# Graph attention and expert layer: indices written by ScalarE, semaphore increments in place of small additions on GpSimd, gathers issued two chunks at a time

**Profile.** One profiled execution on the slowest core, in us unless ns is written; L12 is line 12 of the kernel. 1 busy time (PEld: TensorE's weight loads), 2 busy tenths in 40 slices (PEclk: granted clock), 3 DMA queues, 4 the chain that ended last, 5 costly groups with the idle time before them and its releaser, 6 DMA issues.

```text
span 4447.2 us, 58888 instructions
## 1 busy us (share of the span) xinstructions
PE 2482.2 (56%) x9759; PEld 1711.3 (38%) x9760; DVE 2400.1 (54%) x6769; ACT 970.9 (22%) x2520; POOL 2612.0 (59%) x3371
## 2 busy tenths in 40 slices
PE   1366663266662771566776577676662374518881
PEld 1255552255552220244444344444431131416661
DVE  7755558755555000577777777777774004410005
ACT  1000000000000110345444444544441010002220
POOL 6177775177774445477777777777774451054441
PEclk9655555555555675565556755656665555559995
DMA  1000000000004112355555555555556212012222
GB/s 45 11 2 2 2 2 1 14 2 2 2 2 132 42 36 45 77 134 137 136 136 135 134 135 134 137 135 136 135 134 221 79 31 68 26 40 72 74 91 91
DMA packets 296924, 330.14 MB, mean 74 GB/s; under 512 B 187609, under 2 KB 242445, under 8 KB 294213
## 3 DMA queue, kind: packets, MB, share of 16 engines
q0 software_dynamic: 103296, 244.56, 20.0%
q1 hardware_dynamic: 193606, 85.35, 7.4%
HBM read 293.62 MB, written 47.65 MB: 77 GB/s over the span
## 4 chain that ended last, share of the span: by engine, by line
PE 18%; issue 14%; DVE 11%; POOL 9%; DMA 8%; DVEq 5%; ACT 2%; POOLq 1%; ACTq 0%; SPq 0%
PE bank L981 6%; POOL arena L640 4%; DMA rows_g<-rows_in,idx_in 3%; PE bank L934 2%; DVE arena L1410 2%; DVE arena L1413 2%; PE bank L972 2%; DVE arena L1432 2%; PE bank L1066 1%; PE bank L1057 1%; PE bank L932 1%; DMA arena<-kv,arena 1%; POOL acc L663 1%; DMA rows_g<-agg_rows,idx_in 1%; POOL qs_rows L628 1%
## 5 line engine op out<-in xcount | busy, mean ns | idle before, releaser
L640 POOL DMA_INDIRECT arena<-kv,arena x896 | 1000.8, 1117 | 310.0 <-issue 288.9
L981 PE MATMUL bank<-arena,con 128*128 128x260 f32 x1776 | 763.5, 603 | 483.8 <-DVE arena L1432 391.6
L564 POOL DMA_INDIRECT ell<-arena x800 | 794.3, 993 | 224.3 <-issue 166.6
L981 PEld LDWEIGHTS bank<-arena,con 128*128 128x128 f32 x1776 | 507.1, 299 | 748.9 <-issue 361.4
L887 PE MATMUL bank<-acc,arena 128*128 (+1 forms) x1600 | 379.8, 390 | 399.5 <-DVE arena L1159 399.5
L538 POOL TENSOR_TENSOR hold_in<-hold_in 128x1 f32<-128x1 f32 x712 | 169.6, 238 | 657.4 <-DVE signal_cell L1645 210.4
L887 PEld LDWEIGHTS bank<-acc,arena 128*128 128x128 f32 x1600 | 356.4, 328 | 452.0 <-issue 443.5
L972 PE MATMUL bank<-arena 40*128 40x384 f32 x476 | 293.7, 758 | 14.9 <-DVE arena L1381 14.6
L1410 DVE TENSOR_TENSOR arena<-arena 128x896 f32<-128x896 f32 x222 | 243.6, 1097 | 74.4 <-DVE arena L1405 73.1
L1413 DVE TENSOR_REDUCE arena<-arena 128x16 f32<-128x896 f32 x222 | 241.6, 1088 | 27.0
L1655 DVE TENSOR_SCALAR rows_o<-bank,arena 128x256 f32<-128x256 f32 x60 | 29.0, 484 | 412.6 <-PE bank L1066 372.8
(11 more groups left out here) (292 smaller groups left out, 4788.0 us busy)
## 6 DMA issues: line engine op xcount, KB each, us to landing
arena<-in_ew_dram SPq DMA_DIRECT2D x16, 1026.0 KB, 5.1
arena<-kv,arena POOLq DMA_INDIRECT x896, 3.4
ell<-arena POOLq DMA_INDIRECT x800, 2.1
arena<-in_Wa_dram SPq DMA_DIRECT2D x4, 2432.0 KB, 21.8
acc_rows<-acc SPq DMA_DIRECT2D x1, 6500.0 KB, 22.7
arena<-picked SPq DMA_DIRECT2D x2, 3200.0 KB, 16.3
arena<-in_Wk_dram SPq DMA_DIRECT2D x2, 1824.0 KB
arena<-in_Wv_dram SPq DMA_DIRECT2D x2, 1824.0 KB
```

The source lines that it names most:

```text
L564: pool.indirect_dma_start(out=ell, out_offset=bass.IndirectOffsetOnAxis(ap=slot[:, b, c:c + 1], axis=0), in_=stage[:, b, c, :], in_offset= ...
L640: pool.indirect_dma_start(out=rows[:, j * C + c, :], out_offset=None, in_=kv, in_offset=bass.IndirectOffsetOnAxis(ap=idx[j][:, c:c + 1], a ...
L981: last = pe.matmul(bank[b][:, 0:PVW], ident, pv[b][:, c, :], start=(c == 0), stop=(c == C - 1))
```

**Timings so far.**

- time, median of 3: 4444.35 us (4442.18 to 4453.42)
- span of the profiled execution: 4447.2 us
- POOL busy: 2612.0 us (59%)
- PE busy: 2482.2 us (56%)
- DVE busy: 2400.1 us (54%)
- ACT busy: 970.9 us (22%)
- chain that ended last: PE 18%, issue 14%, DVE 11%, POOL 9%, DMA 8%, DVEq 5%

**Reference program.**

```python
K = typed_linear(x, Wk, bk, node_type)
Q = typed_linear(x, Wq, bq, node_type)
V = typed_linear(x, Wv, bv, node_type)
e0, e1, e2 = (time_emb(edge_attr[:, i], w_time, b_time) for i in range(3))
att, v = edge_msgs(K[row], Q[col], V[row], e1, e2)
att_i, v_i = edge_msgs(K[col], Q[row], V[col], e2, e1)
att = seg_softmax(att, col, n)
att_i = seg_softmax(att_i, row, n)
agg = segment_sum([v * att, e0], col) + segment_sum([v_i * att_i, e0], row)
o = typed_linear(concatenate([agg, agg]), Wa, ba, node_type)
```

**Modification.** Each `hold` becomes `issue`, one semaphore increment on POOL that stands behind the same waits. In the attention the copy of the indices moves from POOL to ScalarE: `indices(g + 4, j)` runs in `embed_rows(g, j)`, behind its wait for the landed rows and ahead of its copies. POOL waits once for two chunks and then issues their eight DMAs; it waits for the later of the two buffers (`4 * h + j - 1` in place of `4 * h + j - 2` for the first of them). VectorE waits for the last index copies at the end.

```diff
@@ -530,17 +530,14 @@
 
         @block.gpsimd
         def _(pool):
-            pool.memset(hold_cells[:, :], 0.0).then_inc(S["s_hold"], 1)
-
-            def hold(n):
-
-                pool.wait_ge(S["s_hold"], n)
-                pool.tensor_tensor(hold_cells[:, 0:1], hold_cells[:, 1:2], hold_cells[:, 2:3], ALU.add).then_inc(S["s_hold"], 1)
+            def issue():
+
+                pool.sem_inc(S["s_issue"], 1)
 
 
             pool.wait_ge(S["s_order"], 1)
             pool.wait_ge(S["s_full"], 16)
-            hold(1)
+            issue()
             for t in range(TILES):
                 pool.indirect_dma_start(
                     out=order, out_offset=bass.IndirectOffsetOnAxis(ap=place_i[:, t:t + 1], axis=0),
...
@@ -555,17 +552,17 @@
                 pool.wait_ge(S["s_start"], l + 1)
                 hi = pool.value_load(fills_i[0:1, 2 * l + 1:2 * l + 2], min_val=1, max_val=GMAX // 16)
                 pool.wait_ge(S["s_fill"], 16 * hi)
-                hold(2 + l * (UNITS + 1))
+                issue()
                 with pool.Fori(0, UNITS // 2, 1) as i:
                     for b in range(2):
                         pool.wait_ge(S["s_slot"], 2 * i + b + 1 + l * UNITS)
-                        hold(2 * i + b + 3 + l * (UNITS + 1))
+                        issue()
                         for c in range(4):
                             pool.indirect_dma_start(
                                 out=ell, out_offset=bass.IndirectOffsetOnAxis(ap=slot[:, b, c:c + 1], axis=0),
                                 in_=stage[:, b, c, :], in_offset=None, bounds_check=GMAX * C * P - 1,
                                 oob_is_err=False).then_inc(s_sc[b], 16)
-            def by_type(sems, table_in, table_out, width, held, pairs, source_in, source_out, last_out, given=0):
+            def by_type(sems, table_in, table_out, width, pairs, source_in, source_out, last_out, given=0):
 
 
 
@@ -576,7 +573,7 @@
                         pool.wait_ge(sems["turned"], j - 1)
                     pool.tensor_copy(idx_in[b][:, :], source_in(j)).then_inc(sems["idx_in"], 1)
                     pool.wait_ge(sems["idx_in"], j + 1)
-                    hold(held(j))
+                    issue()
                     pool.indirect_dma_start(
                         out=rows_g[b][:, :], out_offset=None, in_=table_in,
                         in_offset=bass.IndirectOffsetOnAxis(ap=idx_in[b][:, 0:1], axis=0),
@@ -588,7 +585,7 @@
                     pool.tensor_copy(idx_out[b][:, :], source_out(j)).then_inc(sems["idx_out"], 1)
                     pool.wait_ge(sems["idx_out"], j + 1)
                     pool.wait_ge(sems["out"], j + 1 + given)
-                    hold(held(j + 2) + 1)
+                    issue()
                     pool.indirect_dma_start(
                         out=table_out, out_offset=bass.IndirectOffsetOnAxis(ap=idx_out[b][:, 0:1], axis=0),
                         in_=rows_o[b][:, 0:width], in_offset=None, bounds_check=last_out,
@@ -606,36 +603,25 @@
                 for b in range(2):
                     pool.wait_ge(sems[f"in{b}"], 16 * (pairs + 1))
                     pool.wait_ge(sems[f"put{b}"], 16 * pairs)
-                hold(held(2 * pairs + 2))
-
-            def held_from(base):
-
-                return lambda j: base + j if isinstance(j, int) and j < 2 else base + 2 * j - 2
-
+                issue()
 
             pool.wait_ge(S["s_full"], 32)
             pool.wait_ge(S["s_rin"], 16)
             pool.wait_ge(S["s_kvz"], 16 * 5)
-            HELD2 = 2 + 2 * (UNITS + 1)
             total = chunk_total(pool)
             node = lambda j: node_of[:, bass.ds(j, 1)]
-            by_type(passes[0], rows_in, kv, ROW, held_from(HELD2), pairs, node, node, TILES * P)
+            by_type(passes[0], rows_in, kv, ROW, pairs, node, node, TILES * P)
 
 
             pool.wait_ge(S["s_qs"], 32)
-            hold(HELD2 + 4 * pairs + 3)
+            issue()
             for b in range(BLOCKS):
                 pool.indirect_dma_start(
                     out=qs_rows, out_offset=bass.IndirectOffsetOnAxis(ap=order_i[:, b:b + 1], axis=0),
                     in_=qs[:, b % TILES, :], in_offset=None).then_inc(S["s_qput"], 16)
-            HELD = HELD2 + 4 * pairs + 4
-
-            def gather(g, j):
-                pool.wait_ge(S["s_payw"], 16 * (g // WIN + 1))
-                pool.tensor_copy(idx[j], payw_i[:, bass.ds((g % (RING * WIN)) * C, C), 0:1]
-                                 .rearrange("p c o -> p (c o)")).then_inc(S["s_idx"], 1)
-                pool.wait_ge(S["s_idx"], g + 1)
-                hold(g + HELD)
+
+            def gather(j):
+
                 for c in range(C):
                     pool.indirect_dma_start(
                         out=rows[:, j * C + c, :], out_offset=None, in_=kv,
@@ -644,32 +630,35 @@
             for j in range(4):
                 if j == 3:
                     pool.wait_ge(S["s_pvd"], 1)
-                gather(j, j)
+                pool.wait_ge(S["s_idx"], j + 1)
+                issue()
+                gather(j)
             rounds = (total + 5) // 4
             with pool.Fori(1, rounds, 1) as h:
-                for j in range(4):
-
-                    pool.wait_ge(S["s_pvd"], 4 * h + j - 2)
-                    pool.wait_ge(s_g[j], 16 * C * h)
-                    gather(4 * h + j, j)
+                for j in (0, 2):
+
+                    pool.wait_ge(S["s_pvd"], 4 * h + j - 1)
+                    pool.wait_ge(S["s_idx"], 4 * h + j + 2)
+                    issue()
+                    gather(j)
+                    gather(j + 1)
             for j in range(4):
                 pool.wait_ge(s_g[j], 16 * C * rounds)
-            hold(HELD + 4 * rounds)
-            pool.memset(hold_cells[:, 3:4], 0.0).then_inc(S["s_pool3"], 1)
+            issue()
+            pool.memset(done_cell[:, :], 0.0).then_inc(S["s_pool3"], 1)
 
             pool.wait_ge(S["s_accw"], 16)
-            hold(HELD + 4 * rounds + 1)
+            issue()
             for b in range(BLOCKS):
                 pool.indirect_dma_start(
                     out=acc_all[:, b, :], out_offset=None, in_=acc_rows,
                     in_offset=bass.IndirectOffsetOnAxis(ap=order_i[:, b:b + 1], axis=0)).then_inc(S["s_accg"], 16)
             pool.wait_ge(S["s_aggw"], 16)
-            HELD4 = HELD + 4 * rounds + 2
-            by_type(passes[1], agg_rows, out_rows, IN, held_from(HELD4), pairs, node, node, TILES * P)
+            by_type(passes[1], agg_rows, out_rows, IN, pairs, node, node, TILES * P)
 
             pool.wait_ge(S["s_order5"], 1)
             pool.wait_ge(S["s_full"], 48)
-            hold(HELD4 + 4 * pairs + 3)
+            issue()
             for t in range(PICKS):
                 pool.indirect_dma_start(
                     out=dispatch, out_offset=bass.IndirectOffsetOnAxis(ap=place5_i[:, t:t + 1], axis=0),
@@ -678,7 +667,7 @@
             pool.wait_ge(S["s_full"], 64)
             pool.wait_ge(S["s_xw"], 16)
             word = lambda k: lambda j: item_of_i[:, bass.ds(j, 1), k]
-            by_type(passes[2], rows_in, picked, IN, held_from(HELD4 + 4 * pairs + 4), expert_pairs(pool),
+            by_type(passes[2], rows_in, picked, IN, expert_pairs(pool),
                     word(0), word(1), PICKS * P, given=2)
 
 
@@ -761,9 +750,16 @@
                 at = bass.ds((w % 2) * WCOL, WCOL)
                 act.activation(emb[:, at, :, :], emb[:, at, :, :], ACT.Sin, scale=-TWO_PI).then_inc(S["s_emb"], 1)
 
+            def indices(g, j):
+
+                act.wait_ge(S["s_payw"], 16 * (g // WIN + 1))
+                act.copy(idx[j], payw_i[:, bass.ds((g % (RING * WIN)) * C, C), 0:1]
+                         .rearrange("p c o -> p (c o)")).then_inc(S["s_idx"], 1)
+
             def embed_rows(g, j):
 
                 act.wait_ge(s_g[j], 16 * C * (g // 4 + 1))
+                indices(g + 4, j)
                 act.wait_ge(S["s_emb"], g // WIN + 1)
                 src = emb[:, bass.ds((g % (2 * WIN)) * C, C), 1, :]
                 for k in range(2):
@@ -789,6 +785,8 @@
                     piece_turned(g // 2 + AHEAD + 2)
 
             act.wait_ge(S["s_init"], 1)
+            for j in range(4):
+                indices(j, j)
             for i in range(AHEAD + 2):
                 piece_in(i)
                 piece_turned(i)
@@ -1480,6 +1478,7 @@
             dve.memset(ex[1], 0.0).then_inc(S["s_pvd"], 4)
 
             dve.wait_ge(S["s_gap"], 2 * total + 4)
+            dve.wait_ge(S["s_idx"], total + 6)
             dve.wait_ge(S["s_emb"], (total + 5) // WIN + 1)
             dve.wait_ge(S["s_ptp"], (total + 1) // 2 + AHEAD + 2)
             dve.wait_ge(S["s_pang"], total // 2 + AHEAD + 2)
```

More of the change, by code:

```diff
@@ L136, in build @@
         zero = sb("zero", [P, 16 * C * PAY])
-        hold_cells = sb("hold_in", [P, 4])
+        done_cell = sb("done_cell", [P, 1])
         signal_cell = sb("signal_cell", [P, 1])
@@ L344, in build @@
```

(2 more changed lines are left out.)

**Forecast.** VectorE was taken to set the pace, 12.59 us per two chunks; the shared wait makes it 15.5, about 325 us lost over 112 pairs. Less gains of 16 and 20 us, net about +285: 4730 us, range 4610 to 4830.

**Outcome.** The edit cost 6.3% of the run time.

The changed kernel takes 4726.31 us (median; 4724.89 to 4727.8) beside 4445.86 us of the kernel before (median of four timed runs, three of which the table above has); the ratio is 1.0631, 95% interval 1.0616 to 1.0646. Slower by 6.3%.

What follows compares the result with a forecast made beforehand.

Steps and rivals of the forecast that it cites:

- The slack: Attention loop: an even chunk's gather has 3.6 us to spare; the shared wait starts it one VectorE chunk later.
- The ring: Attention loop: value product's end through gather, ScalarE and VectorE to the next one's end, 15.5 us per two chunks, before 12.59.
- ScalarE's sines: Attention loop: sines, in order between row copies and exponentials, could add to the time; no size given.
- the 325 us of the prediction: Attention loop: loss from 2.9 us more per pair of chunks, over 112 pairs.
- ScalarE's index copy as a term of the ring: Attention loop: index copy, about 0.2 us, counted within ScalarE's 0.7 us between landing and VectorE's start.
- The gains: Without the additions: up to 16 us less in the ell scatter, perhaps 20 us less in the typed passes.
- The other side: Attention: POOL sets the pace mostly, paired gathers run early enough, 0.4 us less per chunk, about 4340 us; faster given 0.1.

Runs made afterwards that it cites:

- run 243: Not a run's label: "that run" is the changed kernel with one wait per chunk again, 4410.3 us; 243 counts gathers in it.

**Why the prediction was right, and where it was not.**

The change slowed the kernel from 4445.9 to 4726.3 us (4730 were forecast) because the gathers of two chunks, a pair, now share one wait. With one wait per chunk put back and everything else of the change kept, the kernel took 4410.3 us, and the attention loop 1515.0 us in place of 1829.6. So the pairing costs about 316 us, and the rest of the change wins about 1%. The pairing put alone into the kernel before, with POOL's additions and index copies still there, took 4930.2 us: the loss needs neither the increments nor ScalarE's index copies.

- **The slack.** The prediction said that the gather of an even chunk had 3.6 us to spare, and that a wait for the later of two buffers would delay it by one VectorE chunk, more than that. This is what happened. The changed kernel's logit product waited 291.4 us for ScalarE's row copies, 110 times, that is once a pair; before, 1.3 us in all. The interval from an odd to an even logit product grew from 5.68 to 8.51 us (medians), 2.83 us, where 2.9 was forecast. With four row buffers and a value product that runs one chunk behind the logits, a pair can't be released earlier; this is read from the program, no run tried more buffers.
- **The ring.** For two chunks the prediction summed 0.8 us from the value product's end to the first DMA, 7.95 to the landing, 0.7 on ScalarE and 6.11 on VectorE, and called it 15.5 us (the terms add up to 15.56). One turn of the changed trace reads 0.88, 7.64, 0.99 and 6.06 us, 15.57. The path is the predicted one; the landing came 0.3 us sooner and ScalarE's part was 0.3 us longer than forecast, which cancel. That turn is shorter than most: the mean over the loop is 16.5 us. Before, too, the mean of two chunks was 13.7 us and not the 12.59 of the one stretch that was read.
- **ScalarE's sines, left out of the sum as something that "could add" to the time.** They did: with the rounding moved ahead of the wait for the rows the kernel took 4666.8 us, 60 us less than the changed one. Behind each sine pass, once in eight chunks, the mean interval had grown from 8.07 to 10.53 us. The total was met although this was left out of the sum, as the late rows themselves cost less over the whole loop than the 325 us of the prediction: the mean interval from odd to even chunks grew by 2.37 us (6.07 to 8.44), 261 us in 110 pairs, since some of these intervals had been long before. 261 and 53 us on the other intervals, the sines' among them, make the 314 us of the loop. Two errors cancelled, and the 4 us between forecast and result say little on the single steps.
- **ScalarE's index copy as a term of the ring.** The prediction counted its 0.2 us in full, on a single path from the landing over VectorE. This step failed: taken off that path, it gave nothing back. With the copy behind the row copies the kernel took 4732.7 us, no less than the 4726.3 of the changed one. VectorE started 0.26 us earlier and then waited for ScalarE's rounding, which stood behind the same landing: two branches of nearly equal length. Only with the rounding moved ahead of the wait for the rows did the same edit bring 20 us (4666.8 to 4646.8).
- **The gains.** 16 us were forecast for the ell scatter and came as 19.8; 20 for the three typed passes and came as about 20 (2.7, 4.3 and 13.5). In the ell scatter an increment leaves no gap of its own: POOL's DMAs stand 0.30 us apart with or without it. With the increments alone in the kernel before it took 4408.2 us.
- **The other side, that POOL sets the pace and the change would win.** POOL was busy for 7 tenths of nearly every slice of the attention and yet did not set its pace. Without the additions the loop took 1510.4 us against 1515.9, and with the index copies gone from POOL as well 1515.0. The 4340 us that this rival would have given had no ground: before the change VectorE waited for rows for 1.3 us in the whole loop.

**What to carry to other kernels.**

When two waits are merged into one, the first of the two transfers starts as late as the second may. Here that turned 4410.3 us into 4726.3. Read its slack in the timeline first: the time from the landing (and what is done to the data) to the first use, against the distance between the two releases. And before work is taken off a ring of waits, look for a second branch between the same two points, in the in-order program of every engine that waits for the landing: what stands behind that wait has become part of the ring.

**What the runs showed of the hardware.**

POOL's instructions were stretched by VectorE's large products. In the kernel before, the 261 gathers that began inside a 128x896 product of VectorE with two SBUF inputs took 1.47 us on average, and the 401 that overlapped none 0.97 us; of the 261, the 42 with 0.9 us or more of the product still ahead took 1.74 us. VectorE's reduction over the same 896 elements had no such effect: 169 gathers began inside one and took 0.97 us on average. The timeline of that kernel has one of either kind:
```profile
2622.65 1.09 DVE L1413 TENSOR_REDUCE arena<-arena 128x16 f32<-128x896 f32 x1
2622.73 0.99 POOL L640 DMA_INDIRECT arena<-kv,arena  x1
...
2625.15 1.09 DVE L1432 TENSOR_TENSOR arena<-arena 128x896 f32<-128x896 f32 x1
...
2625.27 1.78 POOL L640 DMA_INDIRECT arena<-kv,arena  x1 [0.30 <-issue]
```
The Trainium skill, "SBUF — State Buffer", section "SBUF: two separate sides", says that VectorE and GpSimd share a port pair as an exclusive lock, taken by a VectorE operation with two SBUF inputs against a GpSimd operation that reads SBUF, and that whichever starts first keeps it for the whole instruction. The 1.78 us of the gather in the last row agree: 0.95 us as elsewhere, and most of the 0.97 us that the product still had to run. The other half the traces do not bear out, that a gather keeps a product waiting to its end: in the kernel before, the 235 products that began inside a gather took 1.09 us on average, like any other. And where the two start together neither waits for long, as in the run with one wait per chunk:
```profile
2610.94 1.14 DVE L1407 TENSOR_TENSOR arena<-arena 128x896 f32<-128x896 f32 x1 [0.33 <-DVE arena L1402]
2610.96 0.94 POOL L626 DMA_INDIRECT arena<-kv,arena  x1 [3.17 <-DVE arena L1429]
```
There the gather took its 0.94 us, and the product 1.14 in place of 1.09, although the product is recorded 0.02 us ahead. In that run 243 gathers began within 0.035 us behind the start of a product: they took 0.94 us on average and the products 1.14. In the kernel before there were 2 such gathers; its next one began 0.043 us behind the start and took 1.86 us. Which of the two had the ports first in those 0.035 us the trace does not show. The phase of POOL against VectorE thus changed the mean gather from 1117 ns before to 972 ns in that run. It was worth time only where the gathers were on the ring: in the kernel with the pairing alone the four DMAs took 5.64 us, in the changed kernel 4.92, and that is 0.72 of the 1.5 us a pair between them. The longer gathers are all of it: the four take 4.62 us in the one and 3.87 in the other, the gaps between them 1.02 and 1.04 us.
